# Attention heads in 64-row halves, with two-bank maxima and split value products

### Which function is being tuned?

```python
def attn(x, Wq, bq, Wk, bk, Wv, bv, Wo, bo):      # layer 0; x: 8 x 512 x 128, 16 heads of 8
    q = (x @ Wq.T + bq).reshape(b, n, H, HD)      # k, v in the same way
    score = jnp.einsum('bihd,bjhd->bhij', q, k)
    attn = jax.nn.softmax(score / SQRT_D, axis=-1)
    o = jnp.einsum('bhij,bjhd->bihd', attn, v).reshape(b, n, f)
    return o @ Wo.T + bo
...
xn = _layernorm(x)
x = x + attn(xn, ...) + experts(xn, ...)          # top 2 of 8 experts, RMS norm, gated MLP
xn = _layernorm(x)
x = x + latent_attention(xn, ...) + fp4_mlp(xn, ...)
```

### What was edited?

Each head gets rows of its own: one head of a pair lies in rows 0 to 50 of queries and keys, the other in rows 64 to 114, so that contractions are 48 (or 51) rows and no zero rows are needed; the two fills of the query tile go. Maxima get four banks, and VectorE reduces two neighbouring banks with one instruction. Scores get two banks instead of three, value sums one instead of two. The probabilities have four buffers instead of two. The value product of a unit is made in two halves of 256 columns at different places of TensorE's queue, and a score product is of the other row half than the maximum product ahead of it. The maximum rows are loaded in six transfers of a row instead of three.

```diff
--- before.py
+++ after.py
@@ -22,6 +22,7 @@
 MROWS = 3
+ROWGRP = 64
...
                 for hp in range(2):
-                    row = hp * KROWS
+                    row = hp * ROWGRP
                     for k in range(3):
                         if n == 0:
                             for _ in range(3 - k):
-                                eng.dma_start(QZ[row:row + D, p, :, hp, :], src[hp, k * D:(k + 1) * D].rearrange("r (x t) -> r x t", t=T)
+                                eng.dma_start(QZ[row:row + D, p, :, :], src[hp, k * D:(k + 1) * D].rearrange("r (x t) -> r x t", t=T)
                                               ).then_inc(s_qk[p], 16)
                                 row += D
...
-                        zero(QZ[:, 1].rearrange("p a s t -> p (a s t)"), s_frame)
                         act.wait_ge(s_w, 16 * len(loads))
...
                         pool.wait_ge(s_hn, 1)
                         scales(1, slice(0, TT))
-                        nc.gpsimd.memset(KS[:, :, :, :], 1.0).then_inc(s_frame, 1)
-                        nc.gpsimd.memset(QZ[:, 0, :, :, :], 0.0).then_inc(s_frame, 1)
+                        nc.gpsimd.memset(KS[:, :, :, :], 1.0).then_inc(s_kframe, 1)
...
-                PR = t("PR", [P, 2, J, T])
+                PB = 4
+                PR = t("PR", [P, PB, J, T])
...
-                QK_LOADS, M_LOADS = 16 * 18, 16 * MROWS
-                SM, AVB, MISC = 3, 5, 7
+                QK_LOADS, M_LOADS = 16 * 18, 16 * 2 * MROWS
+                SM, AVB, MISC = 2, 6, 7
...
+                def max_bank(u, i):
+                    return SM + (4 * u + i) % 4
+
+                def head_at(n):
+                    return n ^ 1
...
                         def load_max(x, xp, g, p):
                             sp.wait_ge(s_m4, x + 1)
-                            for m in range(MROWS):
-                                row = 2 * KROWS + m
-                                sp.dma_start(QZ[row:row + 1, p, 2 * g:2 * g + 2, :, :].rearrange("p a h (b t) -> p (a h b) t", t=P),
-                                             mrow[:, xp, m, :]).then_inc(s_mrow[xp], 16)
+                            for hp in range(2):
+                                for m in range(MROWS):
+                                    row = hp * ROWGRP + KROWS + m
+                                    sp.dma_start(QZ[row:row + 1, p, 2 * g:2 * g + 2, :].rearrange("p a (b t) -> p (a b) t", t=P),
+                                                 mrow[8 * hp:8 * hp + 8, xp, m, :]).then_inc(s_mrow[xp], 16)
 
...
                         def exps(b, p, edge, u, which):
-                            if not (edge == 0 and u < 2):
-                                act.wait_ge(s_av, b * 16 + (u - 1))
-                            for j in which:
-                                pos = 4 * u + j
+                            if not (edge == 0 and u < PB):
+                                act.wait_ge(s_av, b * 16 + (u - PB + 1))
+                            for n in which:
+                                pos = 4 * u + n
                                 act.wait_ge(s_sc, b * 64 + (pos + 1))
-                                nc.scalar.activation(PR[:, u % 2, j, :], ps[:, pos % 3, :], ACT.Exp, scale=scale).then_inc(s_pr, 1)
+                                nc.scalar.activation(PR[:, u % PB, head_at(n), :], ps[:, pos % 2, :], ACT.Exp, scale=scale).then_inc(s_pr, 1)
...
-                            nc.scalar.copy(OA[:, half, :], ps[:, AVB + half, :]).then_inc(s_oa, 1)
+                            nc.scalar.copy(OA[:, half, :], ps[:, AVB, :]).then_inc(s_oa, 1)
...
                         def step(b, p, turn, edge):
                             for u in range(16):
                                 exps(b, p, edge, u, range(3))
+                                if u == 0 and edge != 0:
+                                    evacuate(b - 1, 1, prev(edge))
+                                if u == 8:
+                                    evacuate(b, 0, edge)
+                                exps(b, p, edge, u, range(3, J))
                                 if u % 4 == 0 and not (edge == B - 1 and u == 12):
                                     g = u // 4
                                     neg_max(b * 4 + (g + 1), (g + 1) % 2, misc(f"m{u}", b, edge),
                                             not (edge == 0 and g == 0))
                                 if u == 6 and edge != 0:
                                     out_T(b - 1, misc("OT", b, edge))
-                                exps(b, p, edge, u, range(3, J))
-                                if u == 0 and edge != 0:
-                                    evacuate(b - 1, 1, prev(edge))
-                                if u == 8:
-                                    evacuate(b, 0, edge)
...
                             for i in which:
                                 n = x * 16 + (4 * u + i)
-                                col = (u // 2) * 8 + (i % 2) * 4 + 2 * (u % 2) + i // 2
-                                dve.wait_ge(s_mxp, n + 1)
-                                nc.vector.reduce_max(mx[:, g % 2, col:col + 1], ps[:, SM + i % 2, :], AX.X).then_inc(s_mxr, 1)
+                                col = (u // 2) * 4 + 2 * (u % 2) + i // 2
+                                dve.wait_ge(s_mxp, n + 2)
+                                nc.vector.reduce_max(mx[:, g % 2, :].rearrange("p (h c) -> p h c", h=2)[:, :, col],
+                                                     ps[:, max_bank(u, i):max_bank(u, i) + 2, :], AX.X).then_inc(s_mxr, 1)
...
                                 for i in range(4):
-                                    if not (edge == B - 1 and g >= 2):
+                                    if i % 2 == 0 and not (edge == B - 1 and g >= 2):
...
                         def heads(p, hp, slot, rows):
-                            return QZ[0:rows, p, slot, hp, :], KS[0:rows, p, slot, :]
+                            at = slice(hp * ROWGRP, hp * ROWGRP + rows)
+                            return QZ[at, p, slot, :], KS[at, p, slot, :]
 
                         def max_products(b, p, turn, edge, g, u, which):
 
                             for i in which:
                                 hp, pl, qt = i % 2, u // 2, 2 * (u % 2) + i // 2
                                 k = 16 * (g + 2) + 4 * u + i
-                                if not (edge == 0 and k < 2):
-                                    pe.wait_ge(s_mxr, b * 64 + (k - 1))
-                                q, kk = heads(p ^ over, hp, 2 * g2 + pl, 2 * KROWS)
-                                nc.tensor.matmul(ps[:, SM + hp, :], q[:, qt * P:(qt + 1) * P], kk, start=True, stop=True
+                                if i % 2 == 0 and not (edge == 0 and k < 4):
+                                    pe.wait_ge(s_mxr, b * 32 + k // 2 - 1)
+                                q, kk = heads(p ^ over, hp, 2 * g2 + pl, KROWS)
+                                nc.tensor.matmul(ps[:, max_bank(u, i), :], q[:, qt * P:(qt + 1) * P], kk, start=True, stop=True
                                                  ).then_inc(s_mxp, 1)
 
                         def transpose_max(x_min1, g, use):
-                            pe.wait_ge(s_mxr, (x_min1 + 2) * 16)
+                            pe.wait_ge(s_mxr, (x_min1 + 2) * 8)
                             if g >= 0:
                                 pe.wait_ge(s_free, use)
                             nc.tensor.transpose(ps[0:16, MISC, 0:P], mx[:, (g + 1) % 2, :], ident[:, :]).then_inc(s_full, 1)
                             g, kt = u // 4, u % 4
                             if kt == 0 and 0 in which:
                                 pe.wait_ge(s_mrow[g % 2], (b * 2 + (g // 2 + 1)) * M_LOADS)
-                            for j in which:
-                                pos = 4 * u + j
-                                if pos >= 3:
-                                    pe.wait_ge(s_pr, b * 64 + (pos - 2))
+                            for n in which:
+                                pos, j = 4 * u + n, head_at(n)
+                                if pos >= 2:
+                                    pe.wait_ge(s_pr, b * 64 + (pos - 1))
                                 elif not first:
-                                    pe.wait_ge(s_pr, (b - 1) * 64 + {0: 64, 1: 62, 2: 63}[pos])
-                                q, k = heads(p, j % 2, 2 * g + j // 2, 2 * KROWS + MROWS)
-                                nc.tensor.matmul(ps[:, pos % 3, :], k[:, kt * P:(kt + 1) * P], q, start=True, stop=True
+                                    pe.wait_ge(s_pr, b * 64 + (pos - 1))
+                                q, k = heads(p, j % 2, 2 * g + j // 2, KROWS + MROWS)
+                                nc.tensor.matmul(ps[:, pos % 2, :], k[:, kt * P:(kt + 1) * P], q, start=True, stop=True
                                                  ).then_inc(s_sc, 1)
 
-                        def apply_values(b, p, edge, u):
+                        def apply_values(b, p, edge, u, half):
```

(41 more changed lines are left out.)

### What did one profiled run look like?

The page is one execution under the profiler, slowest core; times in us unless marked ns, Lnnn a source line. Parts: engine busy times, 40 slices in busy tenths (PEclk is TensorE's granted clock), DMA queues, the critical chain, the costliest instruction groups (busy, mean ns, idle before and its releaser), DMA issues. The chain is left out here.

```text
span 1231.3 us, 17409 instructions
## 1 busy us (share of the span) xinstructions
PE 1012.6 (82%) x4837; PEld 544.7 (44%) x4837; DVE 863.2 (70%) x1403; ACT 719.6 (58%) x1277; POOL 648.6 (53%) x608
## 2 busy tenths in 40 slices
PE   0663899999999999999958999999816899999994
PEld 0442122323232323232227666776604676677773
DVE  5456877676767676767518777776616999999993
ACT  2554266666656565656637667777505666666652
POOL 7632233232323231111215777777544999999995
PEclk9876699999989998999879999999957999999996
DMA  9262031212121212020023444444042011110000
GB/s 286 64 141 54 27 65 32 49 34 47 34 46 31 48 33 35 17 36 2 1 64 114 130 128 129 130 130 130 30 62 35 7 20 26 26 18 9 5 10 13
DMA packets 78035, 70.78 MB, mean 57 GB/s; under 512 B 14314, under 2 KB 68718, under 8 KB 77102
## 3 DMA queue, kind: packets, MB, share of 16 engines
q1 hardware_dynamic: 62510, 54.91, 17.4%
q0 software_dynamic: 13440, 14.56, 5.4%
q10 hardware_dynamic: 2016, 0.50, 0.2%
HBM read 50.79 MB, written 24.96 MB: 62 GB/s over the span
## 5 line engine op out<-in xcount | busy, mean ns | idle before, releaser
L728 DVE TENSOR_REDUCE mx_a<-ps 128x1 f32<-128x512 f32 x512 | 327.6, 684 | 147.9 <-PE ps L806 144.8
L671 ACT ACTIVATE PR_a<-ps 128x512 f32<-128x512 f32 x512 | 283.7, 599 | 119.1 <-PE ps L826 110.7
L806 PE MATMUL ps<-KS,QZ 96*128 96x512 bf16 x512 | 208.6, 408 | 24.5 <-DMA bo_a<-in_bo 11.0
L826 PE MATMUL ps<-QZ,KS 99*128 99x512 bf16 x512 | 198.1, 392 | 21.2 <-ACT PR_a L671 20.5
L156 POOL TENSOR_TENSOR mrow_a<-nm_a,unit_col 16x128 bf16<-16x128 f32 x32 | 12.4, 389 | 341.0 <-ACT nm_a L677 341.0
L1318 POOL TENSOR_TENSOR pv<-ex,qkv 128x2048 f32<-128x2048 f32 x32 | 150.6, 4708 | 11.8 <-ACT ex L1557 11.7
L806 PEld LDWEIGHTS ps<-KS,QZ 96*128 96x128 bf16 x512 | 50.3, 98 | 236.8 <-DVE mx_a L728 194.0
L838 PE MATMUL ps<-PR_a,VA 128*32 128x512 f32 x1024 | 139.1, 616 | 0.7 <-ACT PR_a L671 0.7
L971 POOL TENSOR_TENSOR w_lo_e<-raw_e,w_hi_e 128x512 fp32r<-128x512 f32 x69 | 89.2, 1307 | 67.8 <-ACT w_hi_e L999 67.4
L1639 PE MATMUL ps<-prod,ident 128*128 128x256 f32 x512 | 114.2, 381 | 8.1 <-issue 7.5
L977 POOL DMA_INDIRECT ytok<-yt_e,dest_e x92 | 94.2, 1024 | 31.5 <-issue 24.0
(11 more groups left out here) (238 smaller groups left out, 1807.2 us busy)
## 6 DMA issues: line engine op xcount, KB each, us to landing
QZ<-qscr SPq DMA_DIRECT2D x96, 64.0 KB
xs<-in_blank SPq DMA_DIRECT2D x1, 6072.0 KB, 23.9
xt_e<-xs SPq DMA_DIRECT2D x23, 264.0 KB, 3.9
raw_e<-in_W1a SPq DMA_DIRECT2D x23, 256.0 KB, 2.9
raw_e<-in_W1b SPq DMA_DIRECT2D x23, 256.0 KB, 3.3
raw_e<-in_W SPq DMA_DIRECT2D x23, 256.0 KB, 3.6
x_tok<-ytok POOLq DMA_DIRECT2D x16, 256.0 KB, 5.0
qscr<-part_p SPq DMA_DIRECT2D x16, 192.0 KB, 2.8
```

Of the source, the lines that this page charges most:

```text
L671: nc.scalar.activation(PR[:, u % 2, j, :], ps[:, pos % 3, :], ACT.Exp, scale=scale).then_inc(s_pr, 1)
L728: nc.vector.reduce_max(mx[:, g % 2, col:col + 1], ps[:, SM + i % 2, :], AX.X).then_inc(s_mxr, 1)
L806: nc.tensor.matmul(ps[:, SM + hp, :], q[:, qt * P:(qt + 1) * P], kk, start=True, stop=True).then_inc(s_mxp, 1)
L826: nc.tensor.matmul(ps[:, pos % 3, :], k[:, kt * P:(kt + 1) * P], q, start=True, stop=True).then_inc(s_sc, 1)
```

### How fast was the old version?

| | before |
|---|---|
| median of 3 runs | 1231.44 us (1227.56 to 1233.63) |
| profiled execution, its own time | 1233.06 us |
| span in the profile | 1231.3 us, granted clock 0.926 |
| TensorE busy | 1012.6 us (82%) |
| VectorE busy | 863.2 us (70%) |
| ScalarE busy | 719.6 us (58%) |
| maximum reductions, VectorE L728 | 512 of 684 ns, 147.9 us idle before them |
| exponentials, ScalarE L671 | 512 of 599 ns, 119.1 us idle before them |

### What was predicted before the run?

With VectorE no longer the limit, two score banks would just keep ScalarE's pace, value halves adding to it. Units save 70 us, value-bank copies and maximum-row transfers return some 15 each: 40 less, 1191 us, between 1145 and 1232.

### Faster or slower?

The edit cost 3.2% of the run time.

The changed kernel takes 1271.58 us (1264.66 to 1276.59), against 1231.59 us of the kernel before timed with it: a ratio of 1.032, 95% interval 1.029 to 1.035. It is 40 us slower where 40 us faster was forecast.

What follows compares the result with a forecast made beforehand.

Steps and rivals of the forecast that it cites:

- the step of the prediction that failed: Attention stage: 128 units priced at likeliest 2.75 us each, 0.55 less apiece, 70 us less.
- The unit: Attention stage, TensorE, VectorE and ScalarE: 2.6 to 2.7 us if row-half products overlap, about 3.0 otherwise; likeliest 2.75.
- What is given back at the ends of groups: Attention stage: value-bank copies between value halves, some 15 us, and score waits from maximum-row transfers, some 15 us.
- the copy of the single value bank: Between two value halves: about 1.4 us twice a batch, where 0.6 was hidden; some 15 us given back.
- late rows of maxima: New groups: six transfers of 0.58 us issue for three make scores wait now and then, some 15 us.
- The two fills at the start: Kernel start: two fills of 7 us go, but are off the path, so nothing was counted.
- The rival: Attention stage: no overlap and doubled shape switches draining 0.2 us more each: 3.5 us a unit, 1265 us; slower 0.12.

### Why was the prediction wrong?

**The main cause: the row-half layout lowers TensorE's clock.** This is the step of the prediction that failed: it priced every unit at the upper clock and had no term for the clock, where the changed kernel spent 40% of the stage at the lower level, by estimate 68 of the 80 us by which the forecast missed. The layout put alone into the kernel before (heads in rows 0 to 50 and 64 to 114, with order and banks untouched) took 1347.4 us against 1230.2, and the granted clock between 150 and 600 us was 0.64 against 0.98. In that run a unit at the upper clock was still 3.30 us, as before, and 4.81 us at the lower. The reverse holds too: with the whole change but the layout the clock was 0.93, against 0.80 in the changed kernel. A third pair has the order and banks of the change and no overlap: 96 rows gave 1269.9 us at 0.93, 48 rows 1304.5 us at 0.75, some 35 us. (The two also differ in which head's score product stands behind a maximum product, and were timed apart, at 1.031 and 1.061 of the kernel before.) The Trainium skill, "TensorE: Matmul & The Clock Gate", Part 1, says that the clock is set by how busy the array has lately been. Idle time goes before most falls in the changed kernel, which agrees; but with the layout alone TensorE was busy 45.3 us of 50 at a clock of 0.50, and before 45.9 us at 1.00, so the time in which matmuls run doesn't tell the two apart. What in the layout does it stays open: no run has 48 rows without the two row halves (one place for both heads, say), so fewer contracted rows and the place in the array aren't separated.

**The waits have a part in it.** That overlap itself leaves TensorE too idle didn't hold: without it the kernel took 1304.5 us, at a lower clock. The waits where a group opens do count: in the changed kernel 25 of 31 falls between 150 and 600 us stand right behind them. But the layout decides how much they cost. With 96 rows, no overlap and the same order the clock fell 13 times and stayed down 4.5 us on average; with 48 rows, no overlap and the same order it fell 22 times and stayed down 10.2 us. With the layout alone, in the order of before, it fell nine times and stayed down 35 us on average. Repeating products in the waits of the changed kernel left 19 falls of its 31 and raised the clock from 0.80 to 0.84. Moving the transpose out of the wait took 1270.8 us at 0.81, but there waits for rows of maxima and keys (39 us on products and 12 on weight loads, against 12 in all in the changed kernel) took the place of the old one, so that run settles nothing. How much of the loss the waits and the layout share, no run tells.

**What the clock costs in the changed kernel**, as an estimate: the lower level holds for 40% of the stage, 0.4 x 526 us = 210 us; a unit takes 3.96 us in it against 2.68, so 53 units lose 1.28 us each, 68 us. Without it the kernel would take about 1204 us, near the forecast 1191. A run bears the rate out: the products repeated in TensorE's waits raised the clock from 0.80 to 0.84, by the same reckoning worth 0.08 x 520 x (1 - 2.68 / 3.96) = 13 us, and the kernel took 1258.1 us, 13.5 less than the change. No run held the clock up in the whole changed kernel, so the full 68 us stay an estimate. With it the miss of 80 us adds up: the units gave 81 us instead of 70, the clock took 68 where nothing was reckoned, and what is left, 53 us, was given back instead of 30.

**The unit: right.** Forecast 2.6 to 2.7 us with overlap and 3.0 without; the traces show 2.68 (product pairs start in the same instant) and 3.10 with 96-row products that can't overlap. The Trainium skill, "TensorEngine Tiling (Array Packing)", Tiling Modes, Key Properties, says that tiles of the array work independently; the trace agrees, with both products of a pair at 599.48 us.

**What is given back at the ends of groups: the term was too small.** The prediction reckoned 30 us, half for the copy of the single value bank and half for late rows of maxima. The whole change without its layout had plain units of 3.10 us, 0.21 less than before, some 27 us less over 128 units, and at a clock only a little lower it took 1269.9 us, 40 more than before. So the reordering gives back some 65 us, of which the clock (0.93 for 0.98) is a smaller part. The traces show where: TensorE waits for ScalarE, which waits for the transposed maxima or the last value half, so that value halves are 3.88 us apart instead of 1.55 where a group opens and the bank is copied; where a group opens without a copy they are 2.92 us apart. In the kernel before the two kinds of place cost 0.6 and 0.8 us (3.90 and 4.07 us between value products for 3.31). With 16 places of each kind that is an estimated 37 of the 65 us. That two score banks are too few to bridge it is argued, not shown. The late rows were hardly a term in the changed kernel: its waits for them come to 1.3 us in the whole stage.

**The two fills at the start** (7 us each) were put at nothing, as off the path. In the six kernels without them the first exponential starts at 128.7 to 137.8 us, in the two with them at 142.9 and 144.5, so their going may have given 5 us or more; with one profile of each kernel, and 9 us between kernels that are alike up to there, that stays open.

**The rival: the wrong mechanism.** It had the slower side at 1265 us, near the measured 1271.6 us, but through products that don't overlap and dearer switches of shape, 3.5 us a unit. They do overlap; and with the value product in one piece, half the switches, the kernel took 1290.7 us and the clock stayed at 0.79. Its sum is off too: 3.5 us a unit makes 24 us more than 3.31, and with the 30 given back 1285 us. That it came near the measured time is luck.

Taken together: the order and the banks alone cost 40 us, the layout alone 117, both 40. In the order of before the layout costs most, as a unit at the lower clock takes 4.81 us there and 3.96 in that of the change. With the order of the change throughout, 48 rows for 96 cost 35 us (1304.5 against 1269.9, no overlap in either), and the overlap, which only both together allow, then won back 33 (1271.6 against 1304.5).

### What carries over to other kernels?

Look at the granted clock of the stage as a quantity that the change may move: before products get narrower or fewer, ask whether what is left still holds it, and price the unit at both levels. Rows of zeros in its products can be worth their place: here, without overlap, the kernel that had them was 35 us faster than the one that had not. And when a bank is taken from one stage of a ring, price the places where the ring closes (copies, transposes, group boundaries) and not only the steady unit.

### What was unexpected in the hardware?

Matmuls of 48 and 51 contracted rows of 512 columns, in the same schedule that held the clock at 0.98 with 96 and 99 rows, let it fall to a mean of 0.64 in the profiled execution. More work on TensorE made the kernel faster: five more products of 48 rows in each of 30 groups took 13.5 us less. And the reduction of two banks at once takes 1224 ns against twice 684 when apart, but the next of a row of single ones starts 0.60 us later (four took 2.48 us), so two banks at once save nothing when reductions queue.
